# An attention and expert kernel on one core: neighbouring projections in two PSUM banks, x turned into other banks, token routing begun early

**Profile.** One profiled execution on the slowest core, in us unless ns is written; L12 is line 12 of the kernel. 1 busy time (PEld: TensorE's weight loads), 2 busy tenths in 40 slices (PEclk: granted clock), 3 DMA queues, 4 the chain that ended last, 5 costly groups with the idle time before them and its releaser, 6 DMA issues. The chain is left out here.

```text
span 2078.1 us, 35224 instructions
## 1 busy us (share of the span) xinstructions
PE 1845.8 (89%) x9447; PEld 1549.2 (75%) x9448; DVE 1188.1 (57%) x3710; ACT 816.1 (39%) x2038; POOL 793.4 (38%) x1242
## 2 busy tenths in 40 slices
PE   6899999999999999999999999999999842999950
PEld 6788788878887888788878887888788732877740
DVE  4445446665666566656656665676567756222237
ACT  1244434434443343444434443444344443333324
POOL 5366423223232333233323332333233333666643
PEclk6899999999999999999999999999999975999975
DMA  9453353323333433243324333333324133444458
GB/s 316 158 167 117 112 190 106 116 98 132 116 106 101 142 101 106 96 142 106 111 94 139 111 104 119 121 107 138 124 74 141 52 122 104 149 156 148 146 210 364
DMA packets 113037, 278.74 MB, mean 134 GB/s; under 512 B 17808, under 2 KB 28064, under 8 KB 103016
## 3 DMA queue, kind: packets, MB, share of 16 engines
q1 hardware_dynamic: 92128, 229.03, 31.7%
q0 software_dynamic: 20816, 48.73, 7.4%
HBM read 207.00 MB, written 70.72 MB: 134 GB/s over the span
## 5 line engine op out<-in xcount | busy, mean ns | idle before, releaser
L847 POOL TENSOR_SCALAR probs<-probs,row_inv 128x128 f32<-128x128 f32 (+3 forms) x512 | 275.7, 584 | 471.3 <-DVE row_inv L1220 466.8
L1127 ACT ACTIVATE probs<-probs,neg_max 128x512 f32<-128x512 f32 (+3 forms) x512 | 283.2, 556 | 410.2 <-DVE neg_max L1212 397.4
L924 PE MATMUL psum<-xT_hi,w_hi 128*128 128x512 f32 x640 | 257.4, 402 | 23.4 <-DVE qT_lo L1233 10.6
L926 PE MATMUL psum<-xT_hi,w_lo 128*128 128x512 f32 x640 | 251.5, 393 | 0.0
L925 PE MATMUL psum<-xT_lo,w_hi 128*128 128x512 f32 x640 | 250.9, 392 | 0.0
L1212 DVE CUSTOM_DVE_ANT_0 probs<-psum,causal 128x512 f32<-128x512 f32 (+3 forms) x512 | 222.8, 487 | 46.5 <-PE psum L926 20.3
L1223 DVE TENSOR_TENSOR pT_lo<-psum,pT_hi 128x512 fp32r<-128x512 f32 (+1 forms) x384 | 206.5, 594 | 9.6 <-ACT pT_hi L1137 9.6
L924 PE MATMUL psum<-wo_hi,oT_hi 128*128 128x512 f32 x512 | 202.7, 396 | 1.4 <-DVE oT_lo L1223 1.4
L926 PE MATMUL psum<-wo_hi,oT_lo 128*128 128x512 f32 x512 | 200.3, 391 | 0.0
L925 PE MATMUL psum<-wo_lo,oT_hi 128*128 128x512 f32 x512 | 199.6, 390 | 0.0
L1137 ACT CAST pT_hi<-psum 128x512 fp32r<-128x512 f32 (+1 forms) x384 | 172.9, 529 | 61.5 <-PE psum L951 61.5
(11 more groups left out here) (248 smaller groups left out, 3813.0 us busy)
## 6 DMA issues: line engine op xcount, KB each, us to landing
w_hi<-split_qk_weights SPq DMA_DIRECT2D x140, 256.0 KB, 2.7
w_lo<-split_qk_weights SPq DMA_DIRECT2D x140, 256.0 KB, 2.9
wo_hi<-split_out_weights SPq DMA_DIRECT2D x28, 1024.0 KB, 5.0
wo_lo<-split_out_weights SPq DMA_DIRECT2D x28, 1024.0 KB, 7.1
c_y<-chosen_rows SPq DMA_DIRECT2D x32, 512.0 KB, 9.1
x_in<-in_L_attn_x_dram SPq DMA_DIRECT2D x8, 1024.0 KB, 6.5
expert_weights<-fill_sb SPq DMA_DIRECT2D x4, 2048.0 KB, 9.2
stage<-expert_weights SPq DMA_DIRECT2D x8, 1024.0 KB, 7.0
```

Source lines behind the costliest of these rows:

```text
L847: last = pool.tensor_scalar(p, p, row_inv[:, buf, i:i + 1], 1.0, ALU.mult, ALU.mult)
L924: pe.matmul(dst, hi_s, hi_m, start=start, stop=False)
L926: return pe.matmul(dst, lo_s, hi_m, start=False, stop=stop)
L1127: last = act.activation(probs[:, buf, a:a + w], probs[:, buf, a:a + w], ACT.Exp, bias=neg_max[:, buf, i:i + 1], scale=-1.0, accum_out=row_ ...
```

**Timings so far.**

- median of 3 runs: 2079.24 us
- the profiled execution's own time: 2079.65 us
- span in the profile: 2078.1 us
- TensorE busy: 1845.8 us (89%)
- VectorE busy: 1188.1 us (57%)
- ScalarE busy: 816.1 us (39%)
- GpSimd busy: 793.4 us (38%)
- TensorE busy in 300 to 500 us, and in the four stretches of 200 us after it to 1300 us: 192.8 us each, granted clock 0.98 to 1.00
- TensorE busy in 1300 to 1500 us: 192.81 us, granted clock 1.00
- route_best in one iteration (lines 278 to 282): from 931.95 to 933.20 us

**Reference program.**

```python
def attention(x, wq, wk, wv, wo):          # causal, softmax over keys, scale 1/sqrt(128)
    q, k, v = x @ wq, x @ wk, x @ wv       # 16, 4 and 4 heads of 128
    k, v = each key head repeated for its 4 query heads
    return (softmax(mask(scale * q @ k.T)) @ v) @ wo

def ffn(x, gate_w, W, atoms, expert_atom_weights, importance, mask_idx):
    logits = clip(x @ gate_w.T, -50, 50)            # 8 experts
    top_w, top_idx = top_k(logits, 2)
    rw = softmax(top_w)
    weighted = (softmax(expert_atom_weights) @ atoms) * sigmoid(importance)
    rows, cols = mask_idx // 512, mask_idx % 512    # 4096 entries
    vals = einsum('tk,tks->ts', rw, weighted[top_idx])
    contrib = segment_sum((x[:, cols] * vals).T, rows, 512)
    return x @ W.T + contrib.T

x = layernorm(x + attention(x, ...))
x = layernorm(x + ffn(x, ...))
```

**Modification.**

- Query and key projections that follow each other go to two banks: the first query of an iteration's next group (kinds "group" and "batch") or the second one (kind "first") goes to BANK_B, and the waits move with it.
- The next batch's x is turned into the first two of the probabilities' banks (3 and 4) in place of BANK_A and BANK_C, one half before and one half after the last rows of the earlier group's output.
- In the kinds "group", "batch" and "end" the routing's steps on VectorE begin right after the first maxima of an iteration, and in all kinds the best experts are chosen ahead of the second values.
- In the kind "end" the last query's projection moves ahead of the turn of the second head's probabilities, and the rows of the earlier group's output move behind it.

The diff, cut to its core (ScalarE's order changes in the same way as VectorE's, and the bank is handed down as an argument):

```diff
-            return (BANK_C, BANK_B)[(pair + half) % 2]
+        def bank_of_pair(pair, half, kind):
+            return (BANK_C, BANK_B)[half] if kind == "first" or pair == 0 else (BANK_B, BANK_C)[half]
+
+        def bank_of_query(h, kind):
+            return BANK_B if (h, kind) in ((0, "group"), (0, "batch"), (1, "first")) else BANK_A
 
...
             def iteration(b, g, it, kind, route):
                 n = it * G
+                if route and kind != "first":
+                    route_rstd(pool, R, it - TT)
                 normalize(n + 1, 1)
                 if kind == "first" and route:
 
@@ -873,7 +878,7 @@
                     wait_apart(pool, s_r_out, 16 * b, s_passed)
                     pool_round(pool, y_acc[:], x_in[:]).then_inc(s_seed, 1)
                 slot(3, it + 1)
-                if route:
+                if route and kind == "first":
                     route_rstd(pool, R, it - TT)
                 normalize(n + 2, 0)
                 slot(4, it + 1)
...
@@ -976,28 +981,21 @@
                 else:
                     pe.wait_ge(s_w_back[j], 32 * (use - RAW + 1))
 
-            def query(n, h, it):
+            def query(h, it, bank):
 
                 weights_ready(1 + h, it)
-                if h == 0:
-                    pe.wait_ge(s_k_lo, it + 1)
-                else:
-                    pe.wait_ge(s_q_lo, n)
-                project(1 + h, s_q)
+                project(1 + h, bank, s_q)
 
             def key(it):
                 weights_ready(0, it)
-                if not (isinstance(it, int) and it == 0):
-                    pe.wait_ge(s_q_lo, it * G)
-                project(0, s_k)
+                project(0, BANK_A, s_k)
 
             def turn_x(b, chunks):
                 if 0 in chunks:
 
                     pe.wait_ge(s_x_in, 16 * (b + 1))
-                    pe.wait_ge(s_q_lo, b * HKV * G)
                     pe.wait_ge(s_pt_lo, 3 * (b * HKV * G - 2) + 3)
-                turn_xT(pe, F, psum, ident, b, chunks)
+                turn_xT(pe, F, psum, ident, b, chunks, BANKS_PT)
 
...
 
             pe.wait_ge(s_xt_lo, C)
             key(0)
-            query(0, 0, 0)
+            pe.wait_ge(s_k_lo, 1)
+            query(0, 0, BANK_A)
             scores(0, 0, True)
-            query(1, 1, 0)
+            query(1, 0, BANK_A)
             pe.wait_ge(s_wv, 2)
 
             def iteration(b, g, it, kind, route):
@@ -1039,34 +1038,40 @@
                 def filler(k):
                     if kind == "first":
                         value_row(b, it, k, route)
-                    elif k:
+                    else:
                         out_rows(k, it - 1, "group", route)
 
-                def values_pair(pair):
-                    if pair == 0:
-                        pe.wait_ge(s_vg, 2 * it + 2)
-                    pe.wait_ge(s_pt_lo, 3 * (n + 2 * pair + 2) + 3)
-                    if pair == 0:
-                        if kind == "batch":
-                            pe.wait_ge(s_xt_lo, (b + 2) * C)
-                        values(n, 0, 0)
-
-                        if kind == "first":
-                            pe.wait_ge(s_v_raw, (b + 1) * TT)
-                        else:
-                            pe.wait_ge(s_y_acc, it * TT + TT)
-                        values(n, 0, 1)
+                def values_first():
+                    pe.wait_ge(s_vg, 2 * it + 2)
+                    pe.wait_ge(s_pt_lo, 3 * (n + 2) + 3)
+                    values(n, 0, 0, kind)
+
+                    if kind == "first":
+                        pe.wait_ge(s_v_raw, (b + 1) * TT)
                     else:
-                        pe.wait_ge(s_o_lo, n + 2)
-                        values(n, 1, 0)
-                        values(n, 1, 1)
+                        pe.wait_ge(s_y_acc, it * TT + TT)
+                    values(n, 0, 1, kind)
+
+                def values_second():
+                    pe.wait_ge(s_pt_lo, 3 * (n + 4) + 3)
+                    if kind in ("group", "batch"):
+                        pe.wait_ge(s_q_lo, n + 5)
+                    pe.wait_ge(s_o_lo, n + 2)
+                    values(n, 1, 0, kind)
+                    if kind == "first":
+                        pe.wait_ge(s_q_lo, n + 6)
+                    values(n, 1, 1, kind)
+
+                def turn_third():
+                    if kind == "batch":
+                        pe.wait_ge(s_xt_lo, (b + 2) * C)
+                    pe.wait_ge(s_o_lo, n + 1)
+                    transposes(n + 2, 0)
 
                 scores(n + 1, 1)
-                if kind == "first":
-                    filler(0)
-                else:
-                    filler(1)
-                query(n + 2, 2, it)
+                filler(0 if kind == "first" else 1)
+                pe.wait_ge(s_q_lo, n + 2)
+                query(2, it, BANK_A)
                 if kind == "first":
                     pe.wait_ge(s_v_raw, b * TT + 1)
                 else:
@@ -1075,31 +1080,52 @@
 
                     pe.wait_ge(R.s_ranks_read, it - TT + 1)
                 transposes(n, 0)
-                filler(1 if kind == "first" else 2)
+                if kind == "end":
+                    pe.wait_ge(s_q_lo, n + 3)
+                    query(3, it, BANK_A)
+                else:
+                    filler(1 if kind == "first" else 2)
                 transposes(n + 1, 1)
                 scores(n + 2, 0)
+                if kind == "end":
+                    filler(2)
+                else:
+                    if kind == "first":
+                        filler(2)
+                    pe.wait_ge(s_q_lo, n + 3)
+                    query(3, it, BANK_A)
+                    if kind == "batch":
+                        turn_x(b + 1, (0, 1))
+                    filler(3)
+                    if kind == "batch":
+                        turn_x(b + 1, (2, 3))
+                scores(n + 3, 1)
+                if kind == "end":
+                    filler(3)
                 if kind == "first":
-                    filler(2)
-                query(n + 3, 3, it)
-                filler(3)
-                if kind == "batch":
-                    turn_x(b + 1, (0, 1))
-                scores(n + 3, 1)
-                if kind == "batch":
-                    turn_x(b + 1, (2, 3))
+                    pe.wait_ge(s_q_lo, n + 4)
+                    key(it + 1)
+                values_first()
+                if kind in ("group", "batch"):
+                    pe.wait_ge(s_q_lo, n + 4)
+                    if kind == "batch":
+                        pe.wait_ge(s_xt_lo, (b + 2) * C)
+                    key(it + 1)
+                turn_third()
                 if kind == "first":
-                    key(it + 1)
-                values_pair(0)
-                if kind in ("group", "batch"):
-                    key(it + 1)
-                pe.wait_ge(s_o_lo, n + 1)
-                transposes(n + 2, 0)
+                    pe.wait_ge(s_k_lo, it + 2)
+                elif kind != "end":
+                    pe.wait_ge(s_o_lo, n + 2)
                 if kind != "end":
-                    query(n + 4, 0, it + 1)
+                    query(0, it + 1, bank_of_query(0, kind))
                 transposes(n + 3, 1)
+                if kind == "first":
+                    pe.wait_ge(s_o_lo, n + 2)
+                elif kind != "end":
+                    pe.wait_ge(s_k_lo, it + 2)
                 if kind != "end":
-                    query(n + 5, 1, it + 1)
-                values_pair(1)
+                    query(1, it + 1, bank_of_query(1, kind))
+                values_second()
                 if kind != "end":
                     scores(n + 4, 0)
...
                 maxima(n + 1, 1)
+                if early:
+                    route_variance(dve, R, tt)
                 if kind != "first":
                     add_rows(it - 1, 1, "group")
                 inverse(n + 1, 1)
-                if kind == "first" and not route:
-                    wait_apart(dve, s_seed, b + 1, s_passed)
-                qT(n + 2, 0)
+                if early:
+                    route_normalize(dve, R, tt)
+                    route_logits(dve, R, tt, (0,))
+                qT(n + 2, 0, BANK_A)
                 pT(n, 0)
-                if kind != "first":
+                if early:
+                    route_logits(dve, R, tt, (1,))
+                if kind not in ("first", "end"):
                     add_rows(it - 1, 2, "group")
-                if route:
+                if kind == "end":
+                    qT(n + 3, 1, BANK_A)
+                if early:
+                    route_logits(dve, R, tt, (2,))
+                pT(n + 1, 1)
+                if late:
                     route_variance(dve, R, tt)
-                pT(n + 1, 1)
                 maxima(n + 2, 0)
-                if route:
+                if kind == "end":
+                    add_rows(it - 1, 2, "group")
+                if late:
```

(132 more changed lines are left out.)

19 lines of the change are left out of this document (9 added, 10 removed).

**Estimate beforehand.** The prediction took TensorE to bound the kernel in the attention stage, with only its waits removable: 70 - 10 - 8 - 2 = 50 us saved, giving 2029 us, with 2017 to 2047 us as the range.

**Effect.** Faster: a run takes 2.4% less time than it did.

| | before | after |
|---|---|---|
| median | 2078.73 us (4 runs, 2077.98 to 2080.32) | 2028.27 us (4 runs, 2027.81 to 2029.24) |
| ratio | | 0.9757, 95% interval 0.974 to 0.9774 |
| span in the profile | 2078.1 us | 2026.7 us |
| TensorE busy, 700 to 900 us | 192.80 us | 196.35 us |
| one batch in the steady part, from ranks to ranks | 201.3 us | 193.9 us |

The change makes the kernel 50.5 us faster. The time of one batch is the sum of four distances, each from the small ranks matmuls of one iteration to those of the next: 46.08 + 46.23 + 55.45 + 53.51 before, and 45.83 + 45.26 + 49.53 + 53.31 after. So 5.9 of the 7.4 us per batch come from the one iteration in which the next x is turned (kind "batch"), and the rest from the other three together.

The account below looks back on a forecast made before the run.

Parts of the forecast that it names:

- 70 us on the side of what goes: TensorE's removable time in the attention: 56.3 us of listed idle in 84 waits plus 0.17 us for each wait.
- 20 us on the side of what comes: Time given back in the attention: 10 us and 8 us of new waits, and 2 us of the wait for x.
- the 24.5 us that the waits listed: TensorE's listed idle for the low part of the turned x, to go with x in the probabilities' banks.
- 0.17 us for each: Extra cost of each TensorE wait beyond its listed idle, as the engine restarts without overlap; counted for 84 waits.
- 2 us might stay: Part of TensorE's wait for x expected to remain after the change: some 2 us in all.
- a wait costs only what it stands: TensorE's waits in the attention were priced at listed idle plus about 0.17 us each, 70 us for 84.
- The waits for the low parts of key and query: TensorE's listed idle in every batch, 9.1 us for the key and 12.0 for a query; the banks remove them.
- the 21 waits for the chosen experts: TensorE's waits for the routing, listed at 10.7 us; early routing has the experts ready before the ranks are asked for.
- the choice of the experts ahead of the probabilities' low parts: On VectorE it takes 1.3 us, giving a new wait of 0.5 us in 21 iterations, 10 us.
- the query's low part in the first iterations: In each batch's first iteration the last values wait for the second query: about 1 us in 8 iterations, 8 us.
- the danger of VectorE blocking on loads and on GpSimd: Early in 28 routed iterations, low parts delayed 2.5 us: 70 us of new waits, near 2100 us; slower had chance 0.03.

**Why the prediction was right in its total, and where it was wrong.**

The prediction was 2029 us with 2017 to 2047 as its range; 2028.27 was measured. The direction holds, and so do the waits that it named. That the total hits within 1 us is luck: the prediction put 70 us on the side of what goes and 20 us on the side of what comes, where the traces show about 82 and 32, and the two errors cancel.

**The main cause is the turn of the next x into the probabilities' banks.** With this part alone in the kernel before, the time fell from 2079.63 to 2045.70 us: 33.9 us of the change's 50.5. In the kernel before, the turned x used banks that the values need, so seven times TensorE stood for 3.5 us until VectorE had taken the low parts; with x in banks 3 and 4 the values run meanwhile.

**What that wait cost was undersized.** The prediction took the 24.5 us that the waits listed and 0.17 us for each, 26 us, of which 2 us might stay. The standing was sized well: 3.74 us for each, 26.2 us in all, and none of it is left in the kernel after. The step that failed is that a wait costs only what it stands. After six of the seven waits the granted clock was at half for a while (0.51 in the stretch that was read, 1.2 GHz), and the 18 matmuls of the values took 5.11 to 5.16 us, once 5.96. After the seventh wait, of the same length, it stayed at 1.00 and they took 3.60 us. That is another 10.1 us, for which the prediction had no term. With x alone moved, the values ran at a clock of 1.00. The Trainium skill, "TensorE: Matmul & The Clock Gate", section "Wait — 56ns, not 53.3ns?", gives 426.7 ns from matmul to matmul at 512 columns for the slow clock and 215.7 ns for the full one. The trace agrees with the first (0.42 to 0.43 us) and shows 0.23 us for the second.

**The waits for the low parts of key and query were sized well, and the second bank removed them.** The prediction counted 32 and 24 places; one of each stands at the start of the kernel and is there in every version (2.9 us listed). The other 31 query waits cost 18.2 us and the 23 of the key 13.2 us, 0.57 to 0.59 us each. The banks gave part of it back: with the routing in its old order the first iterations still wait 4.2 us in 8 places for a query ahead of their second values. With the x and the banks moved but the routing in its old order the kernel took 2018.71 us, 27.0 us less than with x alone (this holds the new order of the last iteration and the new place of the turn of x as well). With the early routing in place the second bank is worth only about 8 us: the kernel after with all queries in one bank took 2036.81 us. The prediction added these savings up as if they were independent; they are not, since the key's wait hides the wait for the probabilities' low parts behind it.

**The early routing was booked near nothing, and it is a loss.** The prediction counted 14 us for the 21 waits for the chosen experts against 10 us for the choice of the experts ahead of the probabilities' low parts, and 8 us for the query's low part in the first iterations. The first item holds (14.0 us). The last one came to 6.7 us in 8 places, of which 4.2 us are there without the early routing too. The middle one came to 20.8 us in 32 places ahead of the last iteration, for two reasons. The forecast wait, ahead of the fourth head's turn, was 0.6 to 0.9 us in 20 places and not 0.5, 14.7 us in all, as the choice holds VectorE for 1.65 us with its last step's completion, and not 1.3. And the variance, normalization and first logit, put behind the first maxima of an iteration, delay the first head's low parts by 0.67 us in one and 0.35 us in the other "group" iteration of six batches, 6.1 us, for which the prediction had no term. It saw the danger of VectorE blocking on loads and on GpSimd there, but it was no blocking: the work itself, 714.49 to 718.45 us with the query's low part and other rows in between, was enough. With the routing back in its old order the kernel took 2018.71 us, 9.6 us less than with the whole change; by the waits of the traces it should be 12 us (20.8 + 2.5 in the first iterations + 2.8 in the last one - 14.0).

**The last iteration was left out of the sum.** It took 48.79 us, from ranks to ranks, in place of 45.65. With its old order of steps it still took 48.38, and with the old place of the routing 46.01, so by one trace of each the early routing costs 2.8 us there, and the order 0.4.

The whole, by the traces: 26.2 us of standing for x, 10.1 of slow clock, 18.2 for the query, 13.2 for the key and 14.0 for the chosen experts are 81.7 us removed; 20.8 + 6.7 + 3.1 us were given back, and 1.1 us more passed after the attention. That leaves 50.0 us, where the spans differ by 51.4; 1.4 us are not accounted for. The prediction had 70 less 20.

What stays open: which of the two halves of the early routing costs more when the other is away, as only the whole was put back; and why the clock fell behind six of seven waits of one length and not behind the seventh.

**What to carry to other kernels.**

Price a wait of a matmul engine by the work behind it as well: look at the distance of the first matmuls after it and at their granted clock, for the list of waits stops where the clock penalty begins. When two waits stand one behind the other on the same in-order helper engine, removing the first buys only what the second does not take (here 8 us and not 31), so savings from one list are not added up. Side work is better put where the helper engine stands idle for an input that isn't there yet: the same choice of experts cost 15 us more when it was moved out of such a gap. Ahead of a result that the bound engine asks for it costs whatever the slack there doesn't cover, here 0.6 to 0.9 of 1.65 us, once the waits that hid it are gone.

**What the runs showed that was not expected.**

The length of a wait does not settle whether the clock falls. After seven waits of 3.48 to 3.59 us TensorE fell to 1.2 GHz six times, at a cost of 1.5 us five times and of 2.4 us once, and once not at all. After 20 waits of 1.08 to 1.55 us, in the kernel with the experts chosen later, it never fell; the 18 matmuls of the values behind the one of 1.55 us took 3.58 us, near their usual 3.47. In the last iteration of the kernel with the routing in its old order, a wait of 2.65 us was followed by 6.8 us at a granted clock of 0.51. In that of the kernel after, a wait of 4.41 us was followed by 10 turns that took 2.37 us at a granted clock of 0.50, where such turns take 1.31 us at 1.00.

GpSimd and VectorE slowed each other where the early routing made them meet. GpSimd's normalization of the probabilities (512 instructions) took 275.7 us before, 276.9 with the routing in its old order and 303.5 after; the 224 logit products on VectorE took 151.2, 151.7 and 162.7 us, single ones 1.12 us in place of 0.68. In the kernel after, 160 of the normalization's instructions overlap a logit product, in the kernel before 29; those of 128x384 took 1.01 us on average with such a product beside them and 0.63 us without. The Trainium skill, "GPSIMD Engine Reference", section "8. Key points", says that GpSimd shares its ways to SBUF with VectorE and that they contend when a VectorE instruction has two inputs there; the logit product has two, and the rows agree. No run here takes the contention away by itself.
